# Attention slots on VectorE: the copy of the turned probabilities ahead of the sum of scores and offsets

## The diff under test

In VectorE's program of a slot, the copy of head-block t (with its waits) now stands ahead of the sum of head-block s. No instruction, wait or tile is added or taken away, and the other engines' programs are as they were.

```diff
--- before.py
+++ after.py
@@ -693,16 +693,6 @@
             def body(b, first, last, least):
                 for slot in range(STEPS):
                     _, s, t, w = slot_work(slot)
-                    if there(s, first, last):
-                        i = s % IN_FLIGHT
-
-                        dve.wait_ge(s_psum, STEPS * b + s + 1)
-                        dve.wait_ge(bias_loaded[i], 16 * (STEPS // IN_FLIGHT * b + s // IN_FLIGHT + 1))
-                        nc.vector.memset(carrier[:, s % 2:s % 2 + 1], 0.0)
-                        place = (STEPS * b + s) % BIAS_SLOTS
-                        nc.vector.tensor_tensor_reduce(out=bias[:, place], in0=ps_s[:], in1=bias[:, place], scale=1.0,
-                                                       scalar=NEG, op0=ALU.add, op1=ALU.min,
-                                                       accum_out=low[:, place:place + 1]).then_inc(s_added, 1)
                     if first and t == 0:
                         dve.wait_ge(fill_psum, 2)
                     if first and t == H:
@@ -720,6 +710,16 @@
                             need(dve, pv_done, CHUNKS * LBS // 2 * b + done, CHUNKS * LBS // 2 * least + done)
                         nc.vector.tensor_copy(probs_t[:, lb % 2, :, h].rearrange("p c (a l) -> p c a l", a=2),
                                               turned_halves.rearrange("p a c l -> p c a l")).then_inc(t_copied, 1)
+                    if there(s, first, last):
+                        i = s % IN_FLIGHT
+
+                        dve.wait_ge(s_psum, STEPS * b + s + 1)
+                        dve.wait_ge(bias_loaded[i], 16 * (STEPS // IN_FLIGHT * b + s // IN_FLIGHT + 1))
+                        nc.vector.memset(carrier[:, s % 2:s % 2 + 1], 0.0)
+                        place = (STEPS * b + s) % BIAS_SLOTS
+                        nc.vector.tensor_tensor_reduce(out=bias[:, place], in0=ps_s[:], in1=bias[:, place], scale=1.0,
+                                                       scalar=NEG, op0=ALU.add, op1=ALU.min,
+                                                       accum_out=low[:, place:place + 1]).then_inc(s_added, 1)
                     if first:
                         keep_filling(slot - 1)
                     lb = w // H - 2 + w % H - 2
```

## The computation

```python
def attention(x):                       # x is layernorm(x), [16, 512, 256]
    Q, K, V = heads(x @ Wq.T + bq), heads(x @ Wk.T + bk), heads(x @ Wv.T + bv)
    rel_k, rel_v = relative_k[rel_pos], relative_v[rel_pos]
    scores = einsum('bhld,bhrd->bhlr', Q, K) * scale
    scores = scores + einsum('bhld,lrd->bhlr', Q, rel_k)        # the offsets
    attn = softmax(scores, axis=-1)
    out = einsum('bhlr,bhrd->bhld', attn, V) + einsum('bhlr,lrd->bhld', attn, rel_v)
    return out.transpose(0, 2, 1, 3).reshape(B, L, D) @ Wo.T + bo
x = x + attention(layernorm(x))
x = x + cross_attention(layernorm(x), ctx, mask)
x = x + ffn(layernorm(x))
```

## Baseline

| | |
|---|---|
| time, median of 3 runs | 446.9 us (445.91 to 452.65) |
| the profiled execution | 441.24 us, its slowest core's span 439.5 us |
| busy share of that span | PE 89%, DVE 69%, ACT 60%, POOL 31% |
| PE, DVE busy and granted clock, 60 to 75 us | 11.72 of 15 us, 12.56 of 15 us, 0.75 |
| the same, 75 to 90 us | 13.24, 9.64, 0.50 |
| the same, 120 to 135 us | 14.48, 11.35, 1.00 |
| the same, 195 to 210 us | 11.50, 9.57, 1.00 |
| the same, 225 to 240 us | 14.87, 10.76, 0.79 |
| DMA engines busy, 120 to 180 us | 0.97 |

### Profiler output for the unedited kernel

One profiled execution on the slowest core, in us unless ns is written; L12 is line 12 of the kernel. 1 busy time (PEld: TensorE's weight loads), 2 busy tenths in 40 slices (PEclk: granted clock), 3 DMA queues, 4 the chain that ended last, 5 costly groups with the idle time before them and its releaser, 6 DMA issues. The chain is left out here.

```text
span 439.5 us, 12540 instructions; the slowest of 8 cores (432.5 to 439.5 us)
## 1 busy us (share of the span) xinstructions
PE 390.3 (89%) x4863; PEld 285.6 (65%) x4863; DVE 305.1 (69%) x784; ACT 263.3 (60%) x573; POOL 137.2 (31%) x193
## 2 busy tenths in 40 slices
PE   6887878899999999987989999999949979889897
PEld 6764554656667766755657767766648635467796
DVE  4752488557777887866758788876224999985882
ACT  4455689756777978876757778842025136564630
POOL 4433122213123313222233222220019507642440
PEclk9896795589999999999879999999988989999999
DMA  7967889999999999999999988965921000000002
GB/s 205 313 213 187 251 254 272 300 281 292 301 298 279 348 279 288 272 296 269 339 298 289 304 273 304 310 200 140 340 90 36 0 0 1 1 1 1 0 1 97
DMA packets 45612, 90.38 MB, mean 206 GB/s; under 512 B 9008, under 2 KB 21424, under 8 KB 45296
## 3 DMA queue, kind: packets, MB, share of 16 engines
q1 hardware_dynamic: 35536, 57.32, 38.9%
q0 software_dynamic: 10016, 32.25, 27.3%
HBM read 49.69 MB, written 39.58 MB: 203 GB/s over the span
## 5 line engine op out<-in xcount | busy, mean ns | idle before, releaser
L657 POOL DMA_DIRECT2D bias<-offset_scratch x128 | 68.8, 538 | 194.1 <-DMA offset_scratch<-offs 160.8
L703 DVE CUSTOM_DVE_ANT_0 bias<-ap_s,bias 128x512 f32<-128x512 f32 x128 | 87.9, 687 | 38.8 <-issue 32.9
L803 ACT ACTIVATE bias<-bias,a_low 128x512 f32<-128x512 f32 x128 | 92.4, 722 | 31.0 <-DVE a_low L703 30.2
L721 DVE COPY probs_turned<-ap_t 128x512 f32<-128x512 f32 x128 | 87.9, 687 | 1.8 <-PE ap_t L877 1.8
L940 PEld LDWEIGHTS ap_rel<-probs_turned,rel_w 128*64 128x64 f32 x1792 | 64.0, 141 | 32.8 <-issue 24.2
L857 PE MATMUL ap_r<-table,q_st 64*128 64x320 f32 (+2 forms) x192 | 72.8, 429 | 11.4 <-ACT offs L784 9.2
L940 PE MATMUL ap_rel<-probs_turned,rel_w 128*64 128x64 f32 x1792 | 80.5, 233 | 2.3 <-DVE a_picked L742 1.1
L868 PE MATMUL ap_s<-k_st,q_st 64*128 64x512 f32 x128 | 68.7, 537 | 4.7 <-DVE a_low L703 4.7
L877 PEld LDWEIGHTS ap_t<-identity,bias 64*128 64x128 f32 x1024 | 58.4, 147 | 22.1 <-issue 20.3
L877 PE MATMUL ap_t<-identity,bias 64*128 64x64 f32 x1024 | 63.6, 238 | 5.8 <-DVE probs_turned L721 4.1
L786 ACT ACTIVATE offs<-ap_r 128x640 f32<-128x640 f32 x64 | 44.7, 698 | 20.1 <-PE ap_r L857 19.6
(11 more groups left out here) (179 smaller groups left out, 613.0 us busy)
## 6 DMA issues: line engine op xcount, KB each, us to landing
offset_scratch<-offs SPq DMA_DIRECT2D x192, 144.0 KB, 5.5
bias<-offset_scratch POOLq DMA_DIRECT2D x96, 256.0 KB, 6.3
offset_scratch<-offs SPq DMA_DIRECT2D x64, 112.0 KB, 4.4
bias<-offset_scratch POOLq DMA_DIRECT2D x32, 192.0 KB, 4.8
rel_w<-in_table_v SPq DMA_DIRECT2D x8, 640.0 KB, 14.4
q_st<-q_scratch SPq DMA_DIRECT2D x16, 128.0 KB, 7.6
k_st<-k_scratch SPq DMA_DIRECT2D x16, 128.0 KB, 5.8
probs_t<-in_w SPq DMA_DIRECT2D x2, 1024.0 KB, 11.1
```

What stands on the lines that cost most here:

```text
L657: pool.dma_start(bias[:, (STEPS * b + load) % BIAS_SLOTS, 0:moved(load // H)], bass.AP(offset_dram.tensor, offset_dram.offset + load % RD_ ...
L703: nc.vector.tensor_tensor_reduce(out=bias[:, place], in0=ps_s[:], in1=bias[:, place], scale=1.0, scalar=NEG, op0=ALU.add, op1=ALU.min, acc ...
L721: nc.vector.tensor_copy(probs_t[:, lb % 2, :, h].rearrange("p c (a l) -> p c a l", a=2), turned_halves.rearrange("p a c l -> p c a l")).th ...
L803: nc.scalar.activation(bias[:, place], bias[:, place], ACT.Exp, bias=low[:, place:place + 1], scale=-1.0, accum_out=sums[:, lb, h:h + 1]). ...
```

## Measured

New time over old: 1.088, so slower.

The changed kernel takes 484.9 us (median of 4 runs, 483.63 to 490.96), against 446.4 us for the kernel before beside it (442.82 to 452.65). The ratio is 1.088, with a 95% interval of 1.079 to 1.098. In some executions the cores of one die show a lower clock and the time is some per cent longer: medians and ranges here are of all executions, ratios of those without it. The profiled executions have spans of 482.1 us (core 4, after) and 439.5 us (core 2, before) on their slowest cores.

What follows compares the result with a forecast made beforehand. TensorE was taken as tightest in the attention stage, DMA queues close behind, the new slot loop then setting the pace; 33 to 40 us more plus a few us for the clock gave 486 us, range 468 to 515 us (8 in 10).

Steps and rivals of the forecast that it cites:

- The loop (scores, transposes, copy, sum): Attention-stage slots: next scores wait for the sum, behind transposes and copy; closes in 2.20 us, not overlappable between slots.
- The sum of the terms: Attention stage: mean slot 2.24 to 2.30 us, 0.26 to 0.32 us more over some 125 slots, 33 to 40 us.
- a lower clock lengthens two links of the loop: Attention stage: emptier TensorE is granted a lower clock, slowing slots; a few us more, up to 30 us at worst.
- The way to the other side: Late offset loads pace attention slots, scores seldom await the sum; about 435 us; chance of over 2% faster 0.05.

## Afterwards

### Why the prediction was right

**The main cause.** The change took away the overlap of the two engines, and the kernel went from 446.4 to 484.9 us in the measured medians. TensorE does scores and then transposes in a slot. Before, VectorE's sum ran while TensorE turned the probabilities, and VectorE waited 1.8 us in all for transposes. With the copy first it stands idle until the transposes, the later group, are done: 103.2 us in all. Then both its instructions run in a row, and the next scores wait for the second, because the scores have one PSUM tile. At full clock the loop closes in 2.14 us a slot, where a slot took 1.90 us before. Moving TensorE's transposes ahead of its scores too, with VectorE as changed, brought the kernel to 449.1 us, 1.012 times the kernel before (1.001 to 1.023), so about one per cent was not regained; moving them in the kernel before alone made 498.55 us (1.127 times). It is the disagreement of the two orders that costs, not the copy being first.

**The loop (scores, transposes, copy, sum) was right.** It was forecast at 2.20 us, and slots measure 2.15 and 2.16. The difference is in the transposes: they were placed 0.33 us behind the start of the scores and took 0.47 us, as in a slot of the kernel before, and ended at 0.80 us. In the changed kernel they end at 0.75 us: 0.26 + 0.49 us in a slot with two matmuls of the offsets, which is the kind that the forecast used, and 0.11 + 0.64 us in a slot with one. Why they start earlier was not tested.

**The sum of the terms was right in total, with its parts a little off.** Forecast was a mean slot of 2.24 to 2.30 us, 33 to 40 us over some 125 slots, and a few us for the clock: 486 us. In the median of the eight cores the mean slot, from the first scores to the last, went from 1.97 to 2.27 us, 38 us over 127 steps; on the slowest cores of the two profiles it went from 1.99 to 2.33 us, 43 us. At full clock it is 0.24 us a slot, which over 127 steps is 30 us, a little under the forecast. The rest, by these figures 8 us on the median core and 13 us on the slowest, is outside the full-clock stretches, and so more than the few us that the forecast added for the clock.

**That a lower clock lengthens two links of the loop (scores and transposes) was right; its size is known only roughly.** From 75 to 120 us the slowest core of the changed kernel has a granted clock of 0.50 and passes 18 scores in 45 us, 2.5 us each. In a slot there the transposes end 1.21 us behind the start of the scores (107.59 to 108.80 us), instead of 0.75 us at full clock. The kernel before passed 8 scores in the 15 us from 75 to 90 us at the same clock, 1.9 us each: its slots did not hang on this loop. The mean granted clock of the eight cores over the whole span went from 0.930 to 0.908. Within the changed kernel a core at 0.883 took 482.1 us and one at 0.924 took 473.4 us, so by an estimate from these two rows a difference of 0.022 is worth 0.022 x 8.7 / 0.041 = 4.7 us. Extra transposes in 11 early slots left the time at 484.6 us, but they raised the mean clock of the eight cores from 45 to 120 us only from 0.66 to 0.73, so they don't test it.

**The way to the other side did not come.** It was that late offset loads set the pace, and that hiding them would bring 435 us. In the changed kernel no wait of VectorE for such a load is left, where 17.5 us stood before. But those waits fell into few slots, 14 of 116, and the new loop holds in all. The kernel with both orders turned hides them without the new loop: its VectorE waits 1.8 us in all for loads, and at 449.1 us it is no faster than the kernel before. The DMA engines of the changed kernel were less busy (0.89 from 135 to 165 us, against 0.96 from 135 to 210 us before), so they don't set its pace. What sets the 1.90 us a slot of the kernel before was not tested.

**What the forecast did not see,** without harm to its number, is that the copy need not stand ahead of the sum at all. With the sum still first and only a wait for the transposes ahead of it, 445 to 452 us was expected; the kernel took 476.8 us. The PSUM tile of the transposes is single too, and the loop transposes, sum, copy, transposes is 2.12 us. With half the copy ahead and half behind, 446 to 458 us was expected, and it took 471.6 us with a loop of 2.03 us. In both, only the loop through the scores had been looked at.

A second tile for the scores or the transposes should open these loops; it wasn't tried. The kernel's PSUM tiles (`ps_r` 2 banks, `ps_s` 1, `ps_t` 2, `ps_rel` 1, `ps_out` 2) fill all eight banks. The transposes leave half of each of their two banks free, but the Trainium skill, "PSUM — Partial Sum Buffer", section "PSUM bank collisions raise a hardware error", says that another engine's access to the same bank and partitions collides even at other columns, so the free halves are no second buffer. No run here shows that.

### What to carry to other kernels

When two engines hand tiles to each other through single buffers, let the consumer take them in the order in which the producer makes them; a consumer that waits for the later tile first loses the producer's time for it in every round. Before such a move, write down the loop through each single tile, not only the one that looks nearest, and compare each with the present time per round. A wait that the move hides pays only in the rounds where it occurs, while a loop that it closes is paid in all of them.

### What the runs showed of the hardware

TensorE can be busy nearly all the time and still be granted half its clock. With the sum first and only a wait for the transposes put ahead of it, the windows view has for 75 to 105 us:

```profile
75.00:105.00 30.00, 28.79 (x203) 16.99 (x200) 17.38 (x52) 17.97 (x48) 7.51 (x14) 0.50 0.88 257
```

It is busy 28.79 of 30 us at 0.50, that is 1.2 GHz. In the kernel before it is busy 11.50 of the 15 us from 195 to 210 us at 1.00. The busy time that the profile shows does not tell the clock. The Trainium skill, "TensorE: Matmul & The Clock Gate", Part 1, says that the clock is throttled by default and that activity of the engine releases it. The row of 75 to 105 us shows activity in this sense and no release, and the measurement decides. What kept the clock down there was not tested.
